# First layer's experts: two waits for GpSimd between the pairs of row transfers

## The chip, the cores and the metric

One core of a Trainium2 chip runs the whole kernel. The metric is the device time of one execution in microseconds (us). Below, TensorE is PE, VectorE DVE, ScalarE ACT and GpSimd POOL, as in the profile's rows; SP is SyncE, which issues plain DMAs.

## The reference

A tower of two layers over 64 x 256 = 16384 tokens of 128 numbers: token lookup, linear attention, a first mixture of experts, softmax attention, a second mixture of experts. The change lies in the first mixture: 32 experts, each of which picks its own 512 tokens, and the results are added back to the tokens' rows.

```python
h = xf @ W_router + b_router
Sm = softmax(h, axis=-1)
G_ek, idx_ek = top_k(Sm.T, k)                 # 32 experts, k = 512 tokens each
tokens = xf[idx_ek]
up = einsum('gjkh,ghf->gjkf', tok_g, W_up) + b_up      # 8 groups of 4 experts share W_up, f = 341
act = silu(up).reshape(E, k, D_FF)
Eout = einsum('ekf,efh->ekh', act, W_down) + b_down
weighted = G_ek[..., None] * Eout
y = zeros((bs, H)).at[idx_ek.reshape(-1)].add(weighted.reshape(-1, H))
```

## The kernel before

The stages follow each other: lookup, first attention and router (to about 330 us), the search for each expert's threshold (to about 436 us), the 32 experts one after the other (to about 815 us), and then the second layer to the end. Only the experts are touched.

A table in DRAM holds a row for each token: its normalized values, its gate probabilities and the running sum of what the experts added. There are three copies of it, and expert e uses copy and buffer e % 3. The 512 tokens of an expert are 4 chunks of 128 rows. For expert e the engines do this:

- GpSimd **takes** the 4 chunks from the table (an indirect DMA for each, function `take`, line 910) and, when a chunk's result is added, **gives** it back (function `give`, line 919).
- PE turns the 4 chunks with transposes (`turn_rows`, line 2150); ACT copies them to `xeT` (line 1119, semaphore `xeT_ready`). PE multiplies them by `W_up` in three pieces of 128, 128 and 85 outputs (line 2162, semaphore `up_mm`, three counts for each expert); ACT applies silu (line 1131). PE then forms the down products, chunk by chunk (line 2178). DVE **weighs** each chunk (line 1574): the gate times the product, added to the row that was taken; this frees the chunk for its give (`ye_ready`).
- Beside this, DVE prepares the token numbers of later experts: `number` for e+2 (lines 1547 to 1559), `rank` and `place` for e+3 (lines 1519 to 1541), with two small PE steps between, `rows` (line 2133) and `bases` (line 2126).
- PE's stretches of fill-in products (line 2144, `stay_warm`) have no result that is used.

The orders are written out by hand, and each engine follows its own:

- PE, for expert e: `rows(e+2)`, two fill-ins, two thirds of the up products of e, `bases(e+3)` (which waits for DVE's `rank(e+3)`), the last third of the up products, three fill-ins, down products of chunks 0 and 1, two fill-ins, **the turn of expert e+1** (which waits until all four takes of e+1 have landed), down products of chunks 2 and 3.
- DVE, for expert e: `number(e+2)`, `rank(e+3)`, `place(e+3)`, then weigh the four chunks of e.
- GpSimd, for expert e: give chunks 0 and 1 of e, take chunks 0 and 1 of e+2, give chunks 2 and 3 of e, take chunks 2 and 3 of e+2. A take also waits until the give that used the same table copy (expert e-1) has landed.
- SP reloads an expert's weights when its down products are done.

So the takes of e+2 are issued while expert e is worked on, and PE needs them in the middle of expert e+1.

Of the kernel before, what the change touches and what calls it, by code (L numbers as in the profile page):

```python
# [24 lines left out]
E0 = 32  # L25
# [64 lines left out]
def lm_tower(nc, x, L0_tok_weight, L0_attn_Wqkv, L0_attn_temperature, L0_attn_Wproj, L0_attn_bproj,  # L90
# [3 lines left out]
    with ExitStack() as ctx:  # L94
# [3 lines left out]
        def sem(name):  # L98
            return ctx.enter_context(nc.semaphore(name))
# [310 lines left out]
        xeT_ready = sem("xeT_ready")  # L410
        wup_in = [sem(f"wup_in{p}") for p in range(2)]
        wdn_in = [sem(f"wdn_in{p}") for p in range(2)]
        up_mm = sem("up_mm")
# [385 lines left out]
        def _(pool):  # L799
# [102 lines left out]
            def take(e, chunks):  # L902
                b = e % NTAB
                if 0 in chunks:
                    pool.wait_ge(idx_ready, e + 1)
                    if e >= NTAB:
                        pool.wait_ge(written[b], 64 * (e // NTAB))
                    pool.nop(nofuse=True)
                for c in chunks:
                    pool.indirect_dma_start(out=rows4[:, b, c], out_offset=None, in_=tables[b],  # L910
                                            in_offset=bass.IndirectOffsetOnAxis(ap=idx[:, e % 4, c:c + 1], axis=0))\
                        .then_inc(xe_in[e % 2], 16)

            def give(e, chunks):
                b = e % NTAB
                for c in chunks:
                    pool.wait_ge(ye_ready, TG * e + c + 1)
                    pool.nop(nofuse=True)
                    pool.indirect_dma_start(out=tables[b], out_offset=bass.IndirectOffsetOnAxis(ap=idx[:, e % 4, c:c + 1], axis=0),  # L919
                                            in_=rows4[:, b, c], in_offset=None).then_inc(written[b], 16)  # L920
# [4 lines left out]
                take(e, range(TG))  # L925
            for e in range(E0):
                for half in ((0, 1), (2, 3)):
                    give(e, half)
                    if e + 2 < E0:
                        take(e + 2, half)  # L930
            for b in range(NTAB):
# [1490 lines left out]
```

## Time and profile before

| | us |
|---|---|
| median of 3 runs | 2492.15 (2488.54 to 2495.53) |
| the profiled execution's own time | 2486.72 |
| its span, first to last instruction | 2485.0 |
| mean granted clock of PE | 0.973 of full speed |

| engine | busy us of the whole span | share |
|---|---|---|
| PE, products | 2269.2 | 91% |
| DVE | 1870.8 | 75% |
| ACT | 1690.8 | 68% |
| POOL | 1415.7 | 57% |

The shares are means over stages with different limits; what the change does is to be read from the experts' stretch alone. In the profile's chain of work that ended last, the takes' DMAs, line 910 and line 919 have 2% each of the whole span; all of that lies in this stretch.

### The profile page before, as it was taken

The page shows a single profiled execution, that of the slowest core. Times are in us where ns is not written, and L with a number is a line of the kernel's source. Part 1 is how long each engine was busy: PE and PEld are TensorE (multiplying, and loading weights), DVE is VectorE, ACT ScalarE, POOL GpSimd, SP SyncE. Part 2 cuts the span into 40 slices and gives each one's busy share as a digit, 9 for nine tenths or more (in the row PEclk, how much of TensorE's full clock was granted, in tenths as well). Part 3 has the DMA queues.
Part 4 walks back from the last instruction along what each step waited for, and adds up shares of the span by engine and source line. Part 5 has one row for each costly group of instructions (what it writes and reads, how often), then busy time and mean ns, then how long its engine had stood idle before and what let it go on. Part 6 is the DMA issues. An engine that isn't in the chain of part 4 may idle for free.

```text
span 2485.0 us, 59252 instructions
## 1 busy us (share of the span) xinstructions
PE 2269.2 (91%) x16748; PEld 1995.0 (80%) x16764; DVE 1870.8 (75%) x8460; ACT 1690.8 (68%) x5249; POOL 1415.7 (57%) x1724
## 2 busy tenths in 40 slices
PE   4999978687778799999999999999999999999977
PEld 3888856454445699999999999999999999999966
DVE  4888767655554588888888887777788888888843
ACT  3787744122222577777777788888888888888855
POOL 6545100567766467878787874444443677447554
PEclk9999989799998899999999999999999999999999
DMA  2676698344444331111111136666664888568687
GB/s 77 207 258 222 218 204 121 96 135 138 142 131 131 115 87 44 48 44 49 44 48 44 49 83 182 168 168 167 163 162 120 243 233 245 152 193 232 166 258 240
DMA packets 357908, 361.96 MB, mean 146 GB/s; under 512 B 35603, under 2 KB 301692, under 8 KB 357584
## 3 DMA queue, kind: packets, MB, share of 16 engines
q1 hardware_dynamic: 321376, 272.95, 40.8%
q0 software_dynamic: 33472, 78.98, 9.7%
q10 hardware_dynamic: 2736, 6.25, 0.8%
q8 instruction: 139, 2.28, 0.4%
q14 instruction: 185, 1.52, 0.2%
HBM read 208.38 MB, written 144.00 MB: 142 GB/s over the span
## 4 chain that ended last, share of the span: by engine, by line
PE 74%; DVE 10%; POOL 5%; issue 4%; DMA 3%; ACT 2%; SPq 1%; ACTq 0%; DVEq 0%; POOLq 0%
PE bank L2210 8%; PE bank L2303 7%; PE bank L2289 7%; PE bank L2221 6%; PE bank L2256 4%; PE bank L2264 4%; PE bank L2209 4%; PE bank L2236 4%; PE bank L2238 4%; PE bank L2237 4%; PE bank L2178 2%; DMA rows<-table,idx 2%; POOL rows L910 2%; PE bank L2006 2%; POOL table L919 2%
## 5 line engine op out<-in xcount | busy, mean ns | idle before, releaser
L948 POOL DMA_INDIRECT zbuf<-pc,kb x248 | 251.1, 1013 | 222.5 <-DVE pc L1863 171.2
L942 POOL DMA_INDIRECT spread_rows<-kb,pos x248 | 252.8, 1020 | 180.8 <-DVE pc L1863 108.1
L2210 PE MATMUL bank<-xT,gT 128*128 128x256 f32 x1024 | 306.3, 381 | 0.0
L1666 DVE COPY pr_place<-bank 128x384 f32<-128x384 f32 x512 | 281.2, 549 | 12.3 <-PE bank L2221 9.3
L1153 ACT ACTIVATE pr_place<-bank,nmax 128x128 f32<-128x128 f32 x512 | 187.8, 367 | 150.8 <-DVE nmax L1646 149.1
L1645 DVE TENSOR_REDUCE nmax<-bank 128x1 f32<-128x128 f32 x512 | 144.3, 282 | 169.6 <-PE bank L2210 167.0
L2303 PE MATMUL bank<-wvo_part,x_part 128*128 128x512 f32 x768 | 268.1, 457 | 0.0
L1163 ACT ACTIVATE bank<-causal 128x384 f32<-128x384 f32 x512 | 253.4, 495 | 19.4 <-PE bank L2394 3.3
L2221 PE MATMUL bank<-ident,pr_place 128*128 128x128 f32 x1536 | 251.6, 273 | 5.5 <-DVE pr_place L1666 5.3
L2221 PEld LDWEIGHTS bank<-ident,pr_place 128*128 128x128 f32 x1536 | 198.2, 141 | 69.9 <-DVE pr_place L1659 5.9
L2289 PE MATMUL bank<-x_part,wqk_part 128*128 128x256 f32 x1536 | 246.3, 296 | 1.2 <-DVE x_part L1806 1.2
L1155 ACT ACTIVATE pr_place<-bank,nmax 128x256 f32<-128x256 f32 x512 | 241.4, 471 | 0.0
L970 POOL TENSOR_SCALAR pr_place<-pr_place,rinv 128x128 f32<-128x128 f32 x256 | 157.0, 613 | 145.5 <-DVE rinv L1652 141.0
L971 POOL TENSOR_SCALAR pr_place<-pr_place,rinv 128x256 f32<-128x256 f32 x256 | 235.4, 920 | 0.0
L1241 ACT ACTIVATE vo_place<-bank 128x512 f32<-128x512 f32 x256 | 153.1, 598 | 111.0 <-PE bank L2303 108.5
L910 POOL DMA_INDIRECT rows<-table,idx x128 | 127.7, 998 | 153.7 <-DVE idx L1559 115.1
L1646 DVE TENSOR_REDUCE nmax<-bank 128x1 f32<-128x256 f32 x512 | 211.9, 414 | 0.1
L2236 PE MATMUL bank<-vo_place,pr_place 128*128 128x128 f32 x1024 | 199.5, 276 | 9.3 <-DVE pr_place L1666 9.3
L2209 PE MATMUL bank<-xT,gT 128*128 128x128 f32 x1024 | 201.4, 278 | 2.0 <-ACT gT L1238 1.9
L2289 PEld LDWEIGHTS bank<-x_part,wqk_part 128*128 128x128 f32 x1536 | 200.7, 191 | 1.9 <-DVE x_part L1806 1.6
L2238 PE MATMUL bank<-vo_place,pr_place 128*128 128x128 f32 x1024 | 198.0, 275 | 0.0
L2237 PE MATMUL bank<-vo_place,pr_place 128*128 128x128 f32 x1024 | 198.0, 275 | 0.0
(363 smaller groups left out, 6440.2 us busy)
## 6 DMA issues: line engine op xcount, KB each, us to landing
pa<-bundle SPq DMA_DIRECT2D x196, 321.0 KB
table<-rows SPq DMA_DIRECT2D x96, 576.0 KB
rows<-table SPq DMA_DIRECT2D x192, 128.0 KB
wu_more<-bundle SPq DMA_DIRECT2D x65, 321.0 KB
kb<-spread_rows SPq DMA_DIRECT2D x248, 65.0 KB
junk<-zbuf SPq DMA_DIRECT2D x31, 512.0 KB
h3buf<-h SPq DMA_DIRECT2D x64, 128.0 KB
kb<-kb SPq DMA_DIRECT2D x31, 256.0 KB
```

The costliest lines, as they stand in the source:

```text
L942: pool.indirect_dma_start(out=spread_rows, out_offset=bass.IndirectOffsetOnAxis(ap=pos[:, k, j:j + 1], axis=0), in_=xr4s[g % 2][:, k, j], ...
L948: pool.indirect_dma_start(out=zbuf, out_offset=bass.IndirectOffsetOnAxis(ap=xu_at(t)[:, C + 1:XW].bitcast(U32), axis=0), in_=yu[:, t % YR] ...
L1163: act.activation(bank[SBANK[u % 2]][:, 0:3 * P], causal[:], ACT.Copy).then_inc(mask_set, 1)
L1666: dve.tensor_copy(prT[:, h % 2], t_bank(u)[:, 0:3 * P]).then_inc(prT_ready, 1)
L2209: pe.matmul(s2[:, 0:P], g[:, 0:P], xT3[:, p, 0:P], start=False, stop=True, skip_group_check=True)
L2210: pe.matmul(s2[:, P:3 * P], g[:, P:2 * P], xT3[:, p], start=False, stop=True, skip_group_check=True)\
L2221: ins = pe.transpose(t_bank(u)[:, k * P:(k + 1) * P], pr[:, u % PRN, k * P:(k + 1) * P], ident[:])
L2236: pe.matmul(o[:, 0:P], prT[:, h % 2, 0:P], v0, start=False, stop=False, skip_group_check=True)
L2237: pe.matmul(o[:, P:2 * P], prT[:, h % 2, P:2 * P], v0, start=False, stop=False, skip_group_check=True)
L2238: pe.matmul(o[:, P:2 * P], prT[:, h % 2, 2 * P:3 * P], v1, start=False, stop=(h == H1 - 1), skip_group_check=True).then_inc(head_mm, 1)
L2289: ins = pe.matmul(bank[GBANK][:, k * 2 * P:(k + 1) * 2 * P], wqk_part[a][:, h + k], x_part[b][:, p], start=(m == 0), stop=(m == 2))
L2303: ins = pe.matmul(bank[VBANK][:, :], x_part[b][:, p, (h % 2) * P:(h % 2 + 1) * P], wvo_part[a][:, 4 * (h // 2):4 * (h // 2) + 4], start=(m ...
```

## The change

GpSimd's loop gets two waits in each round but the last. After the gives of chunks 0 and 1 of e it waits until the turned rows of e+1 are copied (`xeT_ready`) before it takes chunks 0 and 1 of e+2. Before the gives of chunks 2 and 3 of e it waits until all three up products of e+1 are done (`up_mm`). Nothing else is changed; lines behind it move down by 4 in the new file.

```diff
             for e in range(E0):
                 for half in ((0, 1), (2, 3)):
+                    if half[0] and e + 1 < E0:
+                        pool.wait_ge(up_mm, 3 * (e + 2))
                     give(e, half)
+                    if not half[0] and e + 1 < E0:
+                        pool.wait_ge(xeT_ready, e + 2)
                     if e + 2 < E0:
                         take(e + 2, half)
```

GpSimd's queue in round e = 1 before (table1 is the copy of expert 1, table0 here that of expert 3; `rows4` is the buffer in SBUF; `written0` says that an earlier give has landed):

```order
L919 DMA table1<-rows4,idx 16384x288 [waits ye_ready] x2
L910 DMA rows4<-table0,idx 128x288 [waits idx_ready,written0]
L910 DMA rows4<-table0,idx 128x288
L919 DMA table1<-rows4,idx 16384x288 [waits ye_ready] x2
L910 DMA rows4<-table0,idx 128x288 x2
```

The same round with the change:

```order
L919 DMA table1<-rows4,idx 16384x288 [waits ye_ready] x2
L910 DMA rows4<-table0,idx 128x288 [waits written0,xeT_ready,idx_ready]
L910 DMA rows4<-table0,idx 128x288
L919 DMA table1<-rows4,idx 16384x288 [waits up_mm,ye_ready]
L919 DMA table1<-rows4,idx 16384x288 [waits ye_ready]
L910 DMA rows4<-table0,idx 128x288 x2
```

No transfer changes its place; the third one of the round now waits for `xeT_ready` and the fifth for `up_mm`, and the three behind that one with it.

PE's queue from the turn of an expert to its last up product is the same before and after (here as before, in full):

```order
L2150 MATMUL bank<-ident,rows 128x128 [waits xe_in0]
L2150 MATMUL bank<-ident,rows 128x128 x3
L2178 MATMUL bank<-wdn,ac 128x128 [waits ye_ready]
L2178 MATMUL bank<-wdn,ac 128x128 x2
L2178 MATMUL bank<-wdn,ac 128x128 [waits ye_ready]
L2178 MATMUL bank<-wdn,ac 128x128 x2
L2133 MATMUL bank<-tab,oneh 128x129 [waits oneh_ready]
L2133 MATMUL bank<-tab,oneh 128x129 x3
L2144 MATMUL bank<-slot 128x512 x2
L2162 MATMUL bank<-xeT,wup 128x512 [waits wup_in0,xeT_ready]
L2162 MATMUL bank<-xeT,wup 128x512
L2126 MATMUL bank<-cum,before 128x2 [waits cum_ready]
```

Behind the last row stands the third up product, `L2162 MATMUL bank<-xeT,wup 85x512`, whose end is the third count of `up_mm`. The first row waits for the four takes of the expert that is turned (`xe_in0`).

## Rows read from the trace of the kernel before

**Rows 1.** Windows: the experts' stretch, with busy time, granted clock and DMA share:
```profile
462.00:802.00 340.00, 267.96 (x1412) 171.19 (x1411) 189.93 (x778) 81.22 (x135) 239.73 (x241) 0.94 0.44 136
```

**Rows 2.** Timeline of TensorE: turned rows of experts 1 and 31:
```profile
461.91 0.60 PE L2150 MATMUL bank<-ident,rows 128*128 128x128 f32 x4
...
801.06 0.60 PE L2150 MATMUL bank<-ident,rows 128*128 128x128 f32 x4
```

**Rows 3.** GpSimd's line 910, all takes: durations (ns), time to landing:
```profile
L910 POOL DMA_INDIRECT rows<-table,idx x128: 952/991/1291, 442.6 to 798.0; - x128
...
DMA to landing us min/median/max: 2.8/2.9/4.0
```

**Rows 4.** Timeline around expert 15's turn: start, duration (us), engine, line, operation:
```profile
618.24 0.35 DVE L1574 SCALAR_TENSOR_TENSOR rows<-bank,gate,rows 128x128 f32<-128x128 f32 x1 [0.19 <-PE bank L2178]
...
619.38 1.00 POOL L919 DMA_INDIRECT table<-rows,idx  x1 [0.49 <-DVE rows L1574]
...
620.74 0.66 PE L2150 MATMUL bank<-ident,rows 128*128 128x128 f32 x4 [1.51 <-DMA rows<-table,idx]
...
621.44 0.60 ACT L1119 ACTIVATE xeT<-bank 128x512 f32<-128x512 f32 x1 [4.29 <-PE bank L2150]
...
621.97 0.99 POOL L910 DMA_INDIRECT rows<-table,idx  x1 [0.30 <-issue]
...
622.78 0.35 DVE L1574 SCALAR_TENSOR_TENSOR rows<-bank,gate,rows 128x128 f32<-128x128 f32 x1 [0.32 <-PE bank L2178]
...
624.53 1.00 POOL L919 DMA_INDIRECT table<-rows,idx  x1 [0.30 <-issue]
...
626.13 0.38 PE L2126 MATMUL bank<-cum,before 128*128 128x2 f32 x2 [1.02 <-DVE cum L1523]
626.38 1.07 PE L2162 MATMUL bank<-xeT,wup 128*85 128x512 f32 x2
...
628.47 1.26 POOL L910 DMA_INDIRECT rows<-table,idx  x1 [0.30 <-issue]
...
631.65 0.66 PE L2150 MATMUL bank<-ident,rows 128*128 128x128 f32 x4 [1.40 <-DMA rows<-table,idx]
```

**Rows 5.** Timeline of TensorE, then GpSimd, over experts 6 to 8:
```profile
519.60 0.80 PE L2150 MATMUL bank<-ident,rows 128*128 128x128 f32 x4 [2.93 <-DMA rows<-table,idx]
...
530.49 0.60 PE L2150 MATMUL bank<-ident,rows 128*128 128x128 f32 x4
...
542.79 0.66 PE L2150 MATMUL bank<-ident,rows 128*128 128x128 f32 x4 [2.85 <-DMA rows<-table,idx]
...
523.02 1.00 POOL L919 DMA_INDIRECT table<-rows,idx  x1 [0.30 <-issue]
...
535.95 1.00 POOL L919 DMA_INDIRECT table<-rows,idx  x1 [0.30 <-issue]
```

**Rows 6.** After waits: TensorE's timeline (experts 6, 10, 30), then clock in windows:
```profile
526.77 1.07 PE L2162 MATMUL bank<-xeT,wup 128*85 128x512 f32 x2
...
565.43 0.66 PE L2150 MATMUL bank<-ident,rows 128*128 128x128 f32 x4 [2.87 <-DMA rows<-table,idx]
...
790.57 1.11 PE L2150 MATMUL bank<-ident,rows 128*128 128x128 f32 x4 [4.16 <-DMA rows<-table,idx]
...
794.89 3.52 PE L2162 MATMUL bank<-xeT,wup 128*128 128x512 f32 x6
...
520.00:521.00 1.00, 1.00 (x7) 1.00 (x6) 0.00 (x0) 0.56 (x1) 0.69 (x2) 0.50 0.32 124
...
790.00:791.00 1.00, 0.43 (x2) 0.43 (x3) 0.00 (x0) 0.00 (x0) 0.72 (x1) 0.50 0.39 152
796.00:797.00 1.00, 1.00 (x3) 0.31 (x3) 0.00 (x0) 0.27 (x1) 0.69 (x2) 0.77 0.91 281
```

**Rows 7.** Timeline at the experts' end: last up products, GpSimd's last give:
```profile
803.27 2.74 PE L2162 MATMUL bank<-xeT,wup 128*128 128x512 f32 x6
...
813.77 0.97 POOL L919 DMA_INDIRECT table<-rows,idx  x1 [0.30 <-issue]
```

## The prediction

> **What bounds the kernel now.** I read the windows first, then single stretches of the timeline, because the shares over the whole span say nothing of this stage. In the experts' stretch no engine is full: of 340 us PE works 268 and POOL 240, and the mean granted clock is 0.94 [rows 1]. Between the turn of expert 1 and that of expert 31 lie 801.06 - 461.91 = 339.15 us, so an expert takes 339.15 / 30 = 11.30 us [rows 2].
>
> The timeline of one expert shows the loop [rows 4]. The turn of expert 15 starts at 620.74, that of expert 16 at 631.65: 10.91 us. GpSimd is nearly full here: eight transfers for each expert, 0.99 us each [rows 3] with a gap of 0.30, make 10.3 us. PE waits for the last take: issued at 628.47, and the turn starts at 631.65, when it has landed (median time to landing 2.9 us [rows 3]). In other places the beat is double: turns at 519.60, 530.49 and 542.79, so 10.89 and 12.30 us, with the long wait before every second turn [rows 5]. That is where the mean of 11.30 comes from.
>
> What matters for the change is where in this loop the up products stand. After the turn of expert 15 come down products, the weighing of the last chunk (622.78), then DVE's numbering for later experts, and PE's step at line 2126, which waits 1.02 us for it, at 626.13. Only behind that stands the third up product, 626.38 + 1.07 = 627.45 [rows 4]. It ends **6.71 us after the turn**. It is set by a chain through PE and DVE that starts at the turn, not by the amount of PE's work.
>
> **The change part by part.** It removes nothing and moves no instruction: two waits are added for GpSimd, and behind them in its queue stands everything it does until the stage ends.
>
> *The wait for the turned rows.* ACT's copy of expert 15's rows ends at 621.44 + 0.60 = 622.04, and the take that would wait for it started at 621.97 [rows 4]. So here it costs under 1 us, and whatever it costs lies inside the second wait, which comes later in the same round: price 0.
>
> *The wait for the up products.* The give of expert 14's chunk 2 started at 624.53, that is 3.79 us after the turn of expert 15 [rows 4]. In the double beat it is 523.02 - 519.60 = 3.42 and 535.95 - 530.49 = 5.46 us [rows 5]. Now it may not start before the up products of expert 15 end, at 6.71 us. How long GpSimd takes to start after an event is seen where it waited for DVE: the weighing ended at 618.24 + 0.35 = 618.59, the give started at 619.38, so 0.79 us [rows 4]. (The lower bound is the bare gap of 0.30.) Behind the waiting give stand another give and two takes. From that first give to the last take are 628.47 - 624.53 = 3.94 us [rows 4], and then 2.9 us to landing. That last take is what the next turn waits for. So from the end of the up products to the next turn there are now at least
>
> 0.79 + 3.94 + 2.9 = 7.63 us,
>
> in series with the 6.71 us from the turn to the end of the up products: 14.34 us for each expert where there were 11.30. Before, the two ran beside each other; **the new wait joins them into one ring**, and no buffer or queue in the kernel lets the next turn come sooner. The other things in the round have room: the gives' landing is asked for only a round later, and the weights that SP reloads come after the down products as before.
>
> *PE's clock.* The wait of PE before the turn grows. In the regular stretch PE was done with its fill-ins at 631.65 - 1.40 = 630.25, which is 2.80 us after the end of the up products [rows 4]; so it will wait 7.63 - 2.80 = 4.8 us in each round. Waits of near 3 us already have two outcomes in this trace. After 2.93 us (turn at 519.60) PE ran at 0.50, its lower level of 1.2 GHz, soon after (window at 520), and the up products ended at 526.77 + 1.07 = 527.84, **8.24 us** after the turn; after 2.87 us (turn at 565.43) the transposes took their full-clock 0.66 us. The only wait above 4 us is the one before expert 30, 4.16 us: the clock was at 0.50 when the turn began and came back in the window at 796, and the up products, which have no step of line 2126 between them there, ended at 794.89 + 3.52 = 798.41, or 7.84 us after the turn [rows 6]; in expert 31, at full clock, 803.27 + 2.74 - 801.06 = 4.95 us [rows 2, 7]. A wait of 4.8 us is nearest to the 4.16 row, so I take the lower level at the start of every round, at the price of the 8.24 row: 8.24 + 7.63 = 15.87 us for an expert. The bounds: at full clock 14.34; if the lower level lasted through the third up product as well, about 1 us more, 17.0 (an estimate from the 1.07 us of that product and the 0.3 us by which the turn of expert 30 was slower than that of expert 6).
>
> The Trainium skill, in "TensorE: Matmul & The Clock Gate", section "HAM oscillation — how this bites in real kernels", says that in a loop whose products are followed by a long wait for a transfer the clock is cut back in each wait, so that every pass starts slow. By that rule the sum is the one at the lower level; without it, it would be the one at full clock. The row of expert 30 agrees with it (0.50 in the window at 790), the one of expert 10 shows that a wait of 2.87 us can go by unpunished.
>
> *The sum.* From the turn of expert 1 to that of 31 there are 30 rounds. The first starts at full clock: 14.34. Then 27 rounds of 15.87 make 428.5. The last two have no step at line 2126: 2 x (7.84 + 7.63) = 30.9. Together 473.8 us against 339.15: **+134.6 us**. At the end six gives remain behind the last wait: from the turn of expert 31, 7.84 + 0.79 + 5 x 1.30 = 15.13 us to the start of the last, against 813.77 - 801.06 = 12.71 before [rows 2, 7]: +2.4. In all +137 us. Against the profiled execution's own 2486.72 that is 2624; that execution is 5.4 us under the median of the runs, so for a median I say 2492.15 + 137 = **2629 us**.
>
> **The rivals.**
>
> *Same ring, full clock.* If the fill-ins on both sides of the wait keep the clock up, 14.34 + 27 x 14.34 + 2 x (4.95 + 7.63) = 426.7, so +87.5, and 4.95 + 0.79 + 6.50 = 12.24 at the end, -0.5: +87, a median of 2579. For it speaks the row of expert 10; against it that the waits are longer than any that this trace shows in the loop.
>
> *The beat is made regular, faster.* The waits could put an end to the double beat, by holding GpSimd until PE has caught up, so that each round takes the 10.91 us of the regular stretch instead of 11.30: 30 x 0.39 = 12 us less, 2480. This decides if GpSimd reaches the give of chunk 2 later than 6.71 + 0.79 = 7.5 us after the turn, so that it finds the up products done. The rows say 3.42, 3.79 and 5.46 us, and once held, GpSimd's lateness delays the very turn it is measured from. I see no way for it.
>
> *The waits are met when GpSimd comes to them*, so that nothing changes, 2492. That would need counts that are reached a round earlier than the code says: three counts for each expert, and the wait in round e asks for e + 2 experts, so the coming expert's products are meant.
>
> **How the numbers follow.** The ring with the lower clock gets 0.74, the ring at full clock or with a mix of both 0.18, something slower still (the lower level through whole rounds, or landings above 2.9 us) 0.03; the regular beat 0.03, waits already met 0.02. The measurement of this kernel can tell about 0.3%, 7.5 us. So slower 0.95, same 0.02, faster 0.03. The range runs from the full-clock ring with the shorter start of GpSimd (0.30 instead of 0.79 us, 30 x 0.49 = 15 less: 2564; I take 2568) to the round of 17.0 us (27 x 1.13 = 31 more: 2660).
>
> **What the changed kernel's profile would show.** The turns of consecutive experts 15 to 16 us apart, all alike, with no double beat. Before each give of chunk 2 GpSimd idle for about 4 us with PE's up product as the releaser; before each take of chunk 0 idle for 1 to 2 us for ACT's copy. PE idle for about 4.8 us before each turn, released by the takes' DMA. The granted clock near 0.50 in the first 4 us after each turn; the rest of the program in its old length, only later. I am wrong if the gives of chunks 2 and 3 start before the up products end, if the turn starts long before the last take lands, or if the turns stay 11 us apart.

## The result and the profile after

The changed kernel takes 2642.12 us (median of 8 runs, 2639.31 to 2645.85) against 2488.40 (8 runs, 2482.12 to 2495.53): a ratio of **1.0618, 95% interval 1.0603 to 1.0634**, 154 us slower. The forecast was slower, at 2629 us.

The windows of the experts' stretch first (PE, PEld, DVE, ACT and POOL busy, then the granted clock, DMA share, GB/s), and the rest of the program behind it:

```profile
474.00:922.00 448.00, 286.16 (x1269) 192.52 (x1269) 178.58 (x729) 72.97 (x122) 226.90 (x217) 0.81 0.30 93
...
970.00:2637.00 1667.00, 1612.28 (x12437) 1505.03 (x12437) 1335.82 (x6094) 1319.60 (x4424) 1012.58 (x1222) 0.99 0.50 139
```

The first window holds 27 rounds, that of [rows 1] 30: GpSimd works 227 us in 448, where it worked 240 in 340, and the mean granted clock is 0.81 instead of 0.94. What follows the experts is as before: 1612 us of PE in 1667 us at 0.99; before it was 1614 in 1670. So all that was lost was lost in the experts.

The timeline of PE shows the turns of experts 1, 2, 14 to 16 and 29 to 31:

```profile
459.69 0.60 PE L2154 MATMUL bank<-ident,rows 128*128 128x128 f32 x4
...
474.51 1.11 PE L2154 MATMUL bank<-ident,rows 128*128 128x128 f32 x4 [5.36 <-DMA rows<-table,idx]
...
673.40 1.12 PE L2154 MATMUL bank<-ident,rows 128*128 128x128 f32 x4 [5.32 <-DMA rows<-table,idx]
...
690.02 1.11 PE L2154 MATMUL bank<-ident,rows 128*128 128x128 f32 x4 [5.25 <-DMA rows<-table,idx]
...
706.65 1.12 PE L2154 MATMUL bank<-ident,rows 128*128 128x128 f32 x4 [5.27 <-DMA rows<-table,idx]
...
922.16 1.12 PE L2154 MATMUL bank<-ident,rows 128*128 128x128 f32 x4 [5.24 <-DMA rows<-table,idx]
...
937.45 1.06 PE L2154 MATMUL bank<-ident,rows 128*128 128x128 f32 x4 [4.78 <-DMA rows<-table,idx]
...
951.66 1.12 PE L2154 MATMUL bank<-ident,rows 128*128 128x128 f32 x4 [4.76 <-DMA rows<-table,idx]
```

From the turn of expert 1 to that of 31 there are 492.0 us, where [rows 2] give 339.15: 152.8 of the 154 us. The beat is single: 16.2 to 16.7 us an expert all through the middle, with 5.2 to 5.4 us of waiting for the takes before each turn, and the turns themselves take 1.1 us, where most took 0.60 or 0.66.

One round, to be laid beside [rows 4]: GpSimd's timeline (with the last give of the stage), then PE's up products and two DVE steps from the timeline of all engines:

```profile
692.57 0.99 POOL L910 DMA_INDIRECT rows<-table,idx  x1 [1.83 <-ACT xeT L1123]
...
699.38 1.52 POOL L919 DMA_INDIRECT table<-rows,idx  x1 [4.55 <-PE bank L2166]
701.21 0.99 POOL L919 DMA_INDIRECT table<-rows,idx  x1 [0.30 <-issue]
702.50 0.99 POOL L910 DMA_INDIRECT rows<-table,idx  x1 [0.30 <-issue]
703.79 0.97 POOL L910 DMA_INDIRECT rows<-table,idx  x1 [0.30 <-DMA table<-rows,idx]
...
965.82 0.97 POOL L919 DMA_INDIRECT table<-rows,idx  x1 [0.30 <-issue]
```

```profile
694.77 2.10 PE L2166 MATMUL bank<-xeT,wup 128*128 128x512 f32 x4
...
697.25 0.38 PE L2130 MATMUL bank<-cum,before 128*128 128x2 f32 x2 [0.39 <-DVE cum L1527]
...
697.50 1.07 PE L2166 MATMUL bank<-xeT,wup 128*85 128x512 f32 x2
...
699.27 0.75 DVE L1545 SCALAR_TENSOR_TENSOR oneh<-slot,edge,from 128x512 f16<-128x512 f16 x1
```

The third up product of expert 15 ends at 697.50 + 1.07 = 698.57, 8.55 us after the turn. The give waits 4.55 us for it and starts at 699.38, 0.81 us later; the last take starts at 703.79, 4.41 us on, and the turn of expert 16 comes 2.86 us after that: 8.55 + 0.81 + 4.41 + 2.86 = 16.63. The rows also show what was not in the forecast: the give takes 1.52 us, not 1.0, and DVE's step that writes `oneh` (line 1545 now, 1541 before) began 0.11 us ahead of it.

The clock in three windows behind the turn of expert 16, at 706.65:

```profile
707.00:708.00 1.00, 1.00 (x7) 1.00 (x6) 0.00 (x0) 0.19 (x1) 0.35 (x1) 0.50 0.13 46
...
711.00:712.00 1.00, 1.00 (x3) 0.66 (x2) 0.96 (x6) 0.00 (x0) 0.47 (x1) 0.50 0.78 217
712.00:713.00 1.00, 1.00 (x3) 0.39 (x2) 0.97 (x7) 0.04 (x1) 0.00 (x0) 0.86 0.97 288
```

PE is at its lower level until some 5.6 us after the turn, as behind the 4.16 us wait of [rows 6]. In the 27 rounds in the middle the clock comes back between 3.0 and 6.1 us after the turn.

The waits in the same stretch (who waited for whom: us in total, times, longest):

```profile
PE bank L2154 <- DMA rows<-table,idx: 142.7, 27, 5.4
...
POOL table L919 <- PE bank L2166: 120.8, 27, 4.6
POOL rows L910 <- ACT xeT L1123: 48.6, 26, 1.9
```

Both new waits bind in nearly every one of the 27 rounds: 4.5 us each for the up products, 1.9 us for the copy.

### The profile page after: what moved, and what is told of

Its sections match the earlier page's. It is cut to its first block, busy times and chain, and to the rows that moved or that the text cites. A ratio compares the mean times of both kernels' runs of the same rounds, so it can differ in the third digit from the quotient of the medians.

```text
span 2637.8 us, 59282 instructions
## 1 busy us (share of the span) xinstructions
PE 2314.1 (88%) x16748; PEld 2034.9 (77%) x16764; DVE 1866.7 (71%) x8460; ACT 1690.7 (64%) x5249; POOL 1427.7 (54%) x1724
## 3 DMA queue, kind: packets, MB, share of 16 engines
q14 instruction: 185, 1.52, 0.2%
## 4 chain that ended last, share of the span: by engine, by line
PE 73%; DVE 11%; DMA 7%; issue 4%; POOL 3%; ACT 1%; SPq 1%; POOLq 0%; DVEq 0%; ACTq 0%
PE bank L2214 8%; PE bank L2307 7%; PE bank L2293 6%; PE bank L2225 6%; PE bank L2260 4%; PE bank L2268 4%; PE bank L2213 4%; PE bank L2240 4%; PE bank L2241 4%; PE bank L2242 4%; DMA rows<-table,idx 3%; PE bank L2182 3%; DMA table<-rows,idx 3%; PE bank L2010 2%; PE bank L2166 2%
## 5 line engine op out<-in xcount | busy, mean ns | idle before, releaser
L1578 DVE SCALAR_TENSOR_TENSOR rows<-bank,gate,rows 128x128 f32<-128x128 f32 x128 | 44.9, 351 | 289.1 <-PE bank L2182 289.1
L919 POOL DMA_INDIRECT table<-rows,idx x128 | 141.9, 1109 | 173.3 <-PE bank L2166 135.9
L2240 PE MATMUL bank<-vo_place,pr_place 128*128 128x128 f32 x1024 | 199.5, 276 | 9.3 <-DVE pr_place L1670 9.3
```

The source lines that it names most:

```text
L2240: pe.matmul(o[:, 0:P], prT[:, h % 2, 0:P], v0, start=False, stop=False, skip_group_check=True)
```

## The experiments

The theory: the second wait joins two stretches that ran beside each other into one ring, turn, up products, gives and takes, landing, turn; what the ring costs is what stands in it, and the long wait that it leaves on PE adds the lower clock. Each ratio is against the kernel before, run on the same chip.

**One wait at a time.** First only the wait for the turned rows:

```diff
-                    if half[0] and e + 1 < E0:
-                        pool.wait_ge(up_mm, 3 * (e + 2))
                     give(e, half)
```

> Only the wait for the turned rows is kept, the wait for the up products is taken out. Theory (the up wait makes the ring, the rows wait lies inside it): nearly all of the +154 us goes. Left is a small ring of its own: turn to copy of rows 1.30 us, start 0.79, six transfers to the start of the last take 5 x 1.30, landing 2.9, together 11.5 us an expert against 11.30 before, up to 11.9 if a transfer is lengthened beside DVE's step: total 2493 to 2506 us, even beat, few waits over 3 us. Rival (the rows wait carries part of the loss): over 2520 us.

Measured: 2498.52 us, ratio 1.0055 (1.0038 to 1.0072), 12 us slower. The beat is nearly even, with 351.7 us for the 30 rounds, so 11.72 us. Its rows show the small ring, two turns of PE first and then GpSimd's first and last take between them:

```profile
637.37 0.66 PE L2152 MATMUL bank<-ident,rows 128*128 128x128 f32 x4 [0.79 <-DMA rows<-table,idx]
...
649.00 0.66 PE L2152 MATMUL bank<-ident,rows 128*128 128x128 f32 x4 [2.12 <-DMA rows<-table,idx]
...
639.46 0.99 POOL L910 DMA_INDIRECT rows<-table,idx  x1 [0.46 <-issue]
...
646.09 0.97 POOL L910 DMA_INDIRECT rows<-table,idx  x1 [0.30 <-issue]
```

From the turn there are 2.09 us to the first take, for which the rows must be copied, 6.63 to the last and 2.91 to the next turn: 11.63. So the wait that looked free is not free alone, but it carries 12 of the 154 us at most. Then only the wait for the up products:

```diff
                     give(e, half)
-                    if not half[0] and e + 1 < E0:
-                        pool.wait_ge(xeT_ready, e + 2)
```

> Only the wait for the up products is kept. Theory: the same time as with both, 2642 us within 5, turns 16.6 us apart; GpSimd waits before chunk 2's give 1.9 us longer and not before chunk 0's take. Rival (the two waits add up): 2585 to 2620 us.

Measured: 2642.06 us, ratio 1.0630 (1.0612 to 1.0647), the same as with both. The two don't add up: the first lies inside the second.

**The clock.** With both waits, 18 more fill-ins in the time in which PE waits:

```diff
             def turn_rows(e):
-                stay_warm(0, 2)
+                stay_warm(0, 20)
```

> Both waits kept, and 18 more fill-in products (about 0.22 us each at full clock, 3.9 us in all) on PE before each turn, where PE waits for the landing anyway; their result is not used. Theory: the ring stays, but at full clock: 6.7 from turn to up products, 0.8 start, 4.4 to the last take, 2.9 landing = 14.8 us an expert, 440 us for the 30 rounds: about 2590 us, granted clock in the stage near 1.0. Rival (the clock costs nothing because DVE sets the ring, or the fill-ins only delay the turn): 2640 us or more.

Measured: 2595.13 us, ratio 1.0439 (1.0422 to 1.0457). The windows of the experts' stretch, and from the timeline of PE the turns of experts 1 and 31 and a round between:

```profile
482.00:880.00 398.00, 330.35 (x1754) 187.38 (x1755) 176.62 (x729) 72.95 (x122) 225.65 (x215) 1.00 0.33 104
```

```profile
467.35 0.60 PE L2154 MATMUL bank<-ident,rows 128*128 128x128 f32 x4
...
689.60 0.66 PE L2154 MATMUL bank<-ident,rows 128*128 128x128 f32 x4 [1.47 <-DMA rows<-table,idx]
...
695.23 1.07 PE L2166 MATMUL bank<-xeT,wup 128*85 128x512 f32 x2
...
698.52 4.48 PE L2148 MATMUL bank<-slot 128*128 128x512 f16 x20
704.38 0.66 PE L2154 MATMUL bank<-ident,rows 128*128 128x128 f32 x4 [1.38 <-DMA rows<-table,idx]
...
907.34 0.66 PE L2154 MATMUL bank<-ident,rows 128*128 128x128 f32 x4 [0.85 <-DMA rows<-table,idx]
```

The clock is at 1.00 through the stretch, the up products end 6.70 us after the turn and the next turn comes after 14.78 us. GpSimd and the transfers are as they were. The 30 rounds take 907.34 - 467.35 = 440.0 us, where they took 492.0 at the lower clock and 339.15 before: **101 us are the ring, 52 us the clock**. The 339.15 hold some time at the lower level too (mean clock 0.94): against the 332.9 us that the kernel before takes with its clock kept up, further down, the ring costs 107 us. In the total 47 of the 52 come back (2642.1 - 2595.1). The fill-ins also stand before the first turns, for which PE need not wait: that of expert 1 comes 7.7 us later (467.35 instead of 459.69).

**What stands behind the wait.** With both waits, the second one moved behind the gives:

```diff
-                    if half[0] and e + 1 < E0:
-                        pool.wait_ge(up_mm, 3 * (e + 2))
                     give(e, half)
+                    if half[0] and e + 1 < E0:
+                        pool.wait_ge(up_mm, 3 * (e + 2))
```

> Both waits kept, the wait for the up products moved from before the gives of chunks 2 and 3 to behind them, before the takes of chunks 2 and 3. Theory (what stands behind the wait is in the ring, 1.3 us a transfer): 6.7 + 0.8 + 1.3 to 1.8 + 2.9 = 11.7 to 12.2 us an expert, up to 13.5 where the clock falls: 2500 to 2555 us. Rival (the wait itself is the price, wherever it stands): near 2642 us.

Measured: 2507.11 us, ratio 1.0097 (1.0080 to 1.0115); 359.1 us for the 30 rounds, 11.97 us each. Both waits together cost 21 us instead of 154 if two gives stand ahead of the second instead of behind it. It then seldom binds: 9 of GpSimd's takes waited for it, for 10 us in all. In this round (PE, then GpSimd) the third up product ended at 659.53 + 1.07 = 660.60, and the take that asks for it had only the usual gap ahead of it.

```profile
659.53 1.07 PE L2166 MATMUL bank<-xeT,wup 128*85 128x512 f32 x2
```

```profile
660.03 0.98 POOL L919 DMA_INDIRECT table<-rows,idx  x1 [0.30 <-issue]
661.32 0.99 POOL L910 DMA_INDIRECT rows<-table,idx  x1 [0.30 <-issue]
```

**The long give.** The second wait asks for ACT's silu of the third product:

```diff
-                        pool.wait_ge(up_mm, 3 * (e + 2))
+                        pool.wait_ge(ac_ready, 3 * (e + 2))
```

> Both waits kept, but the second asks for ACT's silu of the third up product instead of the product itself, so it ends 0.72 us later. In the changed kernel the give behind this wait takes 1.52 us instead of 1.0, always beside DVE's 0.75 us step that writes oneh, which begins 0.1 us before it. Theory (that step is what lengthens the give): the give now starts just behind the step, takes 1.0 us, and an expert takes 16.63 + 0.72 - 0.52 = 16.83 us: 2648 us. Rival (the first transfer behind the wait is long by itself): 1.5 us again, 17.35 us an expert: 2662 us.

Measured: 2649.97 us, ratio 1.0647 (1.0617 to 1.0677), rounds of 16.8 us. In the timeline of all engines:

```profile
701.93 0.75 DVE L1545 SCALAR_TENSOR_TENSOR oneh<-slot,edge,from 128x512 f16<-128x512 f16 x1
...
702.75 1.00 POOL L919 DMA_INDIRECT table<-rows,idx  x1 [5.13 <-ACT ac L1135]
```

The give now starts behind DVE's step and takes 1.00 us. A wait that ends 0.7 us later costs 0.2 us a round more; the rest comes back because the give no longer runs beside that step.

**Two of the three up products.** The third product stands behind the step for which PE waits for DVE's numbering; the wait now asks for the two ahead of it:

```diff
-                        pool.wait_ge(up_mm, 3 * (e + 2))
+                        pool.wait_ge(up_mm, 3 * (e + 2) - 1)
```

> Both waits kept, but the second asks for two of the three up products. The third stands behind the step for which PE waits for DVE's numbering. Theory (the ring holds DVE's numbering, not PE's products): from turn to second product 4.4 us at full clock instead of 6.7, so 12.0 to 13.2 us an expert, PE's wait is short again and the clock mostly full: 2509 to 2545 us. Rival (it is PE's work that counts, and one product of 1.07 us less): 15.6 us an expert, 2611 us.

Measured: 2555.84 us, ratio 1.0274 (1.0245 to 1.0303): between both forecasts. The rounds take 13.6 us, with the granted clock at 0.88 in the stretch; I had expected it to stay up. The same with 10 more fill-ins before each turn (`stay_warm(0, 12)`):

> As e6_two_up_products (second wait for two of the three up products; 13.6 us an expert there, with PE at the lower clock after each turn), with 10 more fill-in products before each turn, 2.2 us at full clock. Theory (what e6 took above its forecast was the clock alone): turn to second product 4.4, start 0.8, 3.9 to 4.4 to the last take, landing 2.85, so 12.0 to 12.5 us an expert: 2508 to 2525 us, clock in the stage 0.97 or more. Rival (something else in the ring): 2540 us or more.

Measured: 2515.41 us, ratio 1.0118 (1.0085 to 1.0150), rounds of 12.2 us.

The windows of the stretch, with two products and without fill-ins, and then with them:

```profile
474.00:840.00 366.00, 267.89 (x1256) 167.09 (x1255) 183.54 (x728) 72.36 (x121) 213.09 (x215) 0.88 0.35 113
```

```profile
474.00:840.00 366.00, 315.08 (x1703) 185.04 (x1701) 185.62 (x759) 83.18 (x138) 242.05 (x238) 1.00 0.39 124
```

So what was missing was the clock. The ring without the third product and the numbering ahead of it is 12.2 us, where with both and at full clock it is 14.8; the product itself is 1.07 of these 2.6 us.

**The kernel before, by the same account.** If what stands ahead of the last take is what counts, the kernel before can be made faster as well. First its clock, with 4 more fill-ins before each turn (`stay_warm(0, 6)`) and no new wait:

> The kernel before, without the two waits, with 4 more fill-in products before each turn (0.86 us at full clock). Theory: the lower clock after the long waits is part of the 11.30 us an expert; without it about 11.0 us (the ring over two experts: weighing of chunk 0 at 9.2 after the turn, start 0.79, seven transfers to the last take 9.1, landing 2.9, together 22.0): 2476 to 2484 us, clock in the stage 0.97 or more. Rival (the fill-ins delay the turns that do not wait): 2487 us or more.

Measured: 2478.09 us, ratio 0.9963 (0.9947 to 0.9979); 332.9 us for the 30 rounds, 11.10 us each, clock 0.99 in the stretch. Then its order:

```diff
-                for half in ((0, 1), (2, 3)):
-                    give(e, half)
-                    if e + 2 < E0:
-                        take(e + 2, half)
+                give(e, (0, 1))
+                if e + 2 < E0:
+                    take(e + 2, range(TG))
+                give(e, (2, 3))
```

> The kernel before, without the two waits, with another order of GpSimd's round: gives of chunks 0 and 1, all four takes of e+2, then the gives of chunks 2 and 3. The gives leave the ring over two experts: 22.0 - 2.6 = 19.4, so 9.7 us an expert, and GpSimd's eight transfers with their gaps, 10.35 us, are then the bound. Theory (what stands before the last take is what counts): 10.4 to 10.6 us an expert, 2461 to 2468 us, no double beat. Rival (GpSimd's own total is the bound already, or the gives landing late hold the next takes): within 5 us of before.

Measured: 2457.31 us, **ratio 0.9878 (0.9857 to 0.9899)**, faster than both kernels; 313.7 us for the 30 rounds, 10.46 us each. GpSimd's timeline over one round, from the first give behind four takes to the same give of the next round:

```profile
678.00 1.00 POOL L919 DMA_INDIRECT table<-rows,idx  x1 [0.30 <-issue]
679.30 0.98 POOL L919 DMA_INDIRECT table<-rows,idx  x1 [0.30 <-issue]
680.59 0.97 POOL L919 DMA_INDIRECT table<-rows,idx  x1 [0.30 <-DMA table<-rows,idx]
681.87 0.97 POOL L919 DMA_INDIRECT table<-rows,idx  x1 [0.30 <-issue]
683.15 0.99 POOL L910 DMA_INDIRECT rows<-table,idx  x1 [0.30 <-issue]
...
687.06 0.95 POOL L910 DMA_INDIRECT rows<-table,idx  x1 [0.30 <-issue]
688.32 1.00 POOL L919 DMA_INDIRECT table<-rows,idx  x1 [0.31 <-issue]
```

Eight transfers in 10.32 us, with nothing but the gap of 0.30 between them: GpSimd is the bound now, as 30 such rounds make 310 of the 313.7 us. The total fell 4 us below the forecast's lower end. With 2 more fill-ins on top:

> As e8_takes_before_last_gives, with 2 more fill-in products before each turn. GpSimd's eight transfers with their gaps, 10.35 us, are the bound, and e8 takes 10.46 us an expert. Theory: at most 0.1 us an expert is left, 2452 to 2459 us, the same as e8 within the measurement. Rival (the lower clock still costs time there): 2450 us or less.

Measured: 2458.30 us, ratio 0.9888 (0.9858 to 0.9919): no difference to the run without them; GpSimd has next to no room left.

## Why the prediction came out as it did

*The ring, as forecast.* The second wait holds the gives until the up products are done, every round, and the next turn waits for the takes behind them. That the wait alone gives the whole time, and that moving it behind the gives takes away most of it, shows that it is the transfers behind the wait that count.

*The first wait at price 0: right beside the second, not by itself.* Alone it costs 12 us. The forecast named its cost as lying inside the second wait, and that is where it went.

*The clock at the lower level: right as to the level, too low in its price.* I took the level from the row of expert 30 and the price from that of expert 6, 8.24 us from turn to up products. Expert 6's turn still ran in part at full clock, and the clock was back 3.8 us after it; behind expert 30's turn it took 5.9 us. In 23 of the 27 rounds in the middle the clock comes back after 3.9 to 6.1 us, and the up products end at 8.50 to 8.56. In the other four it is back after 3.0 to 3.1 us, and they end at 8.13 to 8.16, though the turn is as slow in these. With the clock kept up it is 6.70, which is the 6.71 of [rows 4]. All 27 rounds have a slow turn of about 1.1 us; the clock in the stretch is 0.81, and 1.00 with fill-ins in the wait. The Trainium skill, in "TensorE: Matmul & The Clock Gate", section "HAM oscillation — how this bites in real kernels", says that such a loop pays for the clock in every pass. The 27 slow turns agree with it.

*The term that was most too small.* From the waiting give to the last take I put 3.94 us, from a stretch in which no give stood beside DVE's `oneh` step; it is 4.41, since the wait now places the give just behind the start of that step. The row of the last take in [rows 4] had the sign of it: 1.26 us at 628.47, where the others took 1.0. I used its start and passed over its duration. In the trace before, DVE's step had begun 0.33 us ahead of that take:

```profile
628.14 0.75 DVE L1541 SCALAR_TENSOR_TENSOR oneh<-slot,edge,from 128x512 f16<-128x512 f16 x1
```

*The sum.* 8.55 + 0.81 + 4.41 + 2.86 = 16.63 against the forecast 8.24 + 0.79 + 3.94 + 2.9 = 15.87: 0.76 us a round. Measured are 447.7 us for the 27 rounds in the middle against 428.5 forecast, 14.82 against 14.34 for the first, 29.5 against 30.9 for the last two; together 492.0 against 473.8. The end of the stage took 14.2 us from the last turn to the last give's start, against 15.1 forecast. So of the 154 us the forecast had 137, 17 too few; the rounds alone were 20 us too low, and the last two and the end 2 too high. In the total only 13 us show, since the kernel before took 2488.40 in these runs and the forecast started from 2492.15: that part is luck.

*The rivals.* The ring at full clock did not come by itself. Made with fill-ins, its 30 rounds take 440.0 us where the forecast had 426.7; that is the longer give again (0.47 us in 28 rounds, 13 us). The even beat does come, with either wait, but at 11.7 us or 16.6, not at 10.91. The wait for the up products was not met beforehand in any of the 27 rounds in the middle.

*Of the experiments' forecasts* the two-product wait missed, by the clock. In the others the measured time lies within the forecast or up to some 5 us beside it.

## What to carry to other kernels

Before a wait is added to a queue that issues transfers, write down what stands behind it up to the transfer that somebody needs next, and where in the consumer's round the awaited event lies: if both lie in the consumer's own loop, they add up. The same account says which order is better, and here it gave 1.2% by putting the takes, which the next turn waits for, ahead of two gives, whose landing is asked for only a round later. A wait that leaves PE idle is to be priced twice, once for the time and once for the clock behind it.

## What the runs showed of the hardware

An indirect transfer that GpSimd starts beside DVE's 0.75 us `oneh` step (scalar_tensor_tensor, 16-bit, both tensors in SBUF) is lengthened until behind the end of that step: 1.52 us for the give that starts 0.11 us into it, 1.26 for the take of [rows 4], 1.00 when it starts just behind it. In both slow cases the transfer ended 0.84 to 0.88 us behind the step. In the experts' stretch of all twelve traces 139 takes and gives started with 0.2 us or more of that step still to run, and all took 1.11 to 1.52 us. Beside DVE's weighing (line 1574 before, also a scalar_tensor_tensor, but with one of its tensors in the bank that PE writes) 287 started with as much of it to run, and none took more than 1.00. The Trainium skill, in "SBUF — State Buffer", section "Who interferes with whom", says that a DVE instruction with two inputs in SBUF contends with a GpSimd instruction that reads SBUF. These rows agree with it; but the two steps differ in type and length as well, so that the second input is the reason is not shown by itself.

With two up products awaited, PE's waits were 3.3 to 4.0 us in nearly all rounds. In nearly all of them the turn behind still took its full-clock 0.66 us, and the clock fell only then:

```profile
650.00:651.00 1.00, 1.00 (x11) 1.00 (x10) 0.17 (x1) 0.60 (x1) 0.18 (x1) 0.89 0.27 106
651.00:652.00 1.00, 1.00 (x8) 0.94 (x8) 0.18 (x1) 0.00 (x0) 0.44 (x1) 0.50 0.11 42
```

So a look at the turn alone would have called this kernel's clock full, while the products behind it ran at half of it. The turn in question is that of expert 15, at 649.46 behind a wait of 3.31 us. In the kernel before, waits of near 2.9 us had gone both ways [rows 5, 6], and one of 2.15 us was already followed by a slow turn (1.11 us, at 496.40).
